# Where two tables in memory are filled from, and the order of work in routing and projection

## The edit

A tile of 128 equal rows is kept on chip (`nothing`). `sent` and `back` are filled from it in 72 transfers of 128 rows (40 and 32), three in each pass of stage a's loop over segments (a pair of chunks), and no longer by two transfers ahead of the stage. In the routing stage the slots of batch 0 are computed before the choice of batch 1, the moments of batches 2 and 3 later, and TensorE's turns, logits and counts are reordered to match. In the projection TensorE turns a chunk two ahead, after the products of the present one, and ScalarE empties the next chunk's turned rows ahead of the copy of V. In both stages the square root is taken by ScalarE, followed by one reciprocal on DVE.

```diff
--- before.py
+++ after.py
...
@@ -153,6 +154,20 @@
         inverse_root(e, q, self.s_root, b, self.var[:, gs], self.rstd[:, gs], self.part[:, gs])
+    def act_root(self, e, q, b, eps):
+        gs = slice(b * TPB, (b + 1) * TPB)
+        q.wait_ge(self.s_mv, gs.stop - 1)
+        e.activation(self.var[:, gs], self.mv[:, gs, 1], ACT.Sqrt, bias=eps[:, 0:1]).then_inc(*self.s_deviation.at(b))
+    def finish(self, e, q, b, minus, s_minus):
+        gs = slice(b * TPB, (b + 1) * TPB)
+        q.wait_ge(self.s_deviation, b)
+        e.reciprocal(self.rstd[:, gs], self.var[:, gs]).then_inc(*self.s_root.at((b, 3)))
+        self.ready(q, b)
+        e.scalar_tensor_tensor(minus[:, gs], self.mv[:, gs, 0], -1.0, self.rstd[:, gs], ALU.mult, ALU.mult).then_inc(*s_minus.at(b))
...
@@ -1120,6 +1136,7 @@
     def sync(self, e, q):
+        self.fill.begin(q)
         self.load(e, 0)
...
@@ -1130,6 +1147,7 @@
                 self.get_rows(e, q, s - 2)
+            self.fill.piece(e, s)
             if s < self.nseg:
...
@@ -1188,6 +1206,8 @@
         k = self.k
+        self.home.fill.begin(q)
+        self.home.fill.rest(e, self.pieces)
         e.dma_start(self.gw[:], k["L0_ffn_gate_w"]).then_inc(*self.l_gate.at("w"))
...
@@ -1218,8 +1238,7 @@
         q.wait_ge(self.s_token)
-        for signal, key in self.home.empty:
-            q.wait_ge(signal, key)
+        self.home.fill.ready(q)
         for b in range(NB):
...
@@ -1272,6 +1291,14 @@
+    def pe_turn(self, e, q, n):
+        if n >= 2:
+            q.wait_ge(self.s_columns, n - 2)
+        q.wait_ge(self.s_xn, 4 * n + 3)
+        for j in range(4):
+            t = e.transpose(self.c.bank(n % 2)[:, j * P:(j + 1) * P], self.xn[:, 4 * n + j, 0:D], self.c.ident[:])
+        t.then_inc(*self.s_turned.at(n))
     def pe_logits(self, e, q, n):
...
@@ -1295,18 +1322,16 @@
         c = self.c
-        for n in range(NTILE // 4 + 4):
-            if n < NTILE // 4:
-                if n >= 2:
-                    q.wait_ge(self.s_columns, n - 2)
-                q.wait_ge(self.s_xn, 4 * n + 3)
-                for j in range(4):
-                    t = e.transpose(c.bank(n % 2)[:, j * P:(j + 1) * P], self.xn[:, 4 * n + j, 0:D], c.ident[:])
-                t.then_inc(*self.s_turned.at(n))
-            if 1 <= n <= NTILE // 4:
-                self.pe_logits(e, q, n - 1)
-            if n >= 4 and n % 2 == 0:
-                self.pe_counts(e, q, n // 2 - 2)
+        self.pe_turn(e, q, 0)
+        self.pe_turn(e, q, 1)
+        for b in range(NB):
+            self.pe_logits(e, q, 2 * b)
+            self.pe_logits(e, q, 2 * b + 1)
+            if b + 1 < NB:
+                self.pe_turn(e, q, 2 * b + 2)
+            self.pe_counts(e, q, b)
+            if b + 1 < NB:
+                self.pe_turn(e, q, 2 * b + 3)
         q.wait_ge(self.s_route, ("pos", NB - 1))
...
@@ -1318,12 +1343,12 @@
-    def dve_norm(self, e, q, b):
-        gs = slice(b * TPB, (b + 1) * TPB)
-        self.norm.batch(e, q, self.X, lambda q, b: q.wait_ge(self.x_loaded[b], "x"), b)
-        self.norm.ready(q, b)
-        e.scalar_tensor_tensor(self.minus[:, gs], self.norm.mv[:, gs, 0], -1.0, self.norm.rstd[:, gs], ALU.mult,
-                               ALU.mult).then_inc(*self.s_minus.at(b))
+    def dve_moments(self, e, q, b):
+        q.wait_ge(self.x_loaded[b], "x")
+        self.norm.moments(e, q, self.X, range(b * TPB, (b + 1) * TPB))
+    def dve_finish(self, e, q, b):
+        self.norm.finish(e, q, b, self.minus, self.s_minus)
...
@@ -1377,14 +1402,21 @@
         c, r, gate = self.c, self.s_route, self.home.gate
-        for b in range(NB + 2):
-            if b < NB:
-                self.dve_norm(e, q, b)
-            if b >= 2:
-                self.dve_slots(e, q, b - 2)
-            if 1 <= b <= NB:
-                q.wait_ge(self.l_gate, "token")
-                self.dve_choose(e, q, b - 1)
+        for b in range(2):
+            self.dve_moments(e, q, b)
+            self.dve_finish(e, q, b)
+        q.wait_ge(self.l_gate, "token")
+        self.dve_choose(e, q, 0)
+        self.dve_slots(e, q, 0)
+        self.dve_choose(e, q, 1)
+        self.dve_moments(e, q, 2)
+        self.dve_finish(e, q, 2)
+        self.dve_slots(e, q, 1)
+        self.dve_moments(e, q, 3)
+        self.dve_finish(e, q, 3)
+        for b in range(2, NB):
+            self.dve_choose(e, q, b)
+            self.dve_slots(e, q, b)
         q.wait_ge(self.s_exp, NB - 1)
...
@@ -1407,16 +1439,29 @@
+    def act_turned(self, e, q, n):
+        q.wait_ge(self.s_turned, n)
+        if n >= 2:
+            q.wait_ge(self.s_logits, n - 2)
+        e.activation(self.xnT[n % 2][:], self.c.bank(n % 2), ACT.Copy).then_inc(*self.s_columns.at(n))
     def scalar(self, e, q):
         c = self.c
-        self.act_rows(e, q, 0)
-        for n in range(NTILE // 4):
-            if n + 1 < NTILE // 4:
-                self.act_rows(e, q, n + 1)
-            q.wait_ge(self.s_turned, n)
-            if n >= 2:
-                q.wait_ge(self.s_logits, n - 2)
-            e.activation(self.xnT[n % 2][:], c.bank(n % 2), ACT.Copy).then_inc(*self.s_columns.at(n))
+        for b in range(2):
+            self.norm.act_root(e, q, b, c.eps)
+            if b == 0:
+                self.act_rows(e, q, 0)
+                self.act_rows(e, q, 1)
+        for b in range(NB):
+            self.act_turned(e, q, 2 * b)
+            self.act_turned(e, q, 2 * b + 1)
+            if b == 1:
+                self.norm.act_root(e, q, 2, c.eps)
+            if b + 1 < NB:
+                self.act_rows(e, q, 2 * b + 2)
+                self.act_rows(e, q, 2 * b + 3)
+            if b == 1:
+                self.norm.act_root(e, q, 3, c.eps)
         flat = lambda a, gs: a[:, gs, :].rearrange("p g e -> p (g e)")
...
@@ -1465,6 +1510,36 @@
         q.wait_ge(self.s_sum, b * TPB + TPB - 1)
+class Fill:
+    def __init__(self, c, sent, back, nothing, loaded):
+        self.loaded = loaded
+        self.s_sent, self.s_back = c.dma("s_sent_empty"), c.dma("s_back_empty")
+        self.nothing, tiles = nothing, lambda a: a.rearrange("(n p) d -> n p d", p=P)
+        self.jobs = [(self.s_sent, tiles(sent)[i]) for i in range(SLOTS // P)] + [(self.s_back, tiles(back)[i]) for i in range(NTILE)]
+    def begin(self, q):
+        q.wait_ge(*self.loaded)
+    def job(self, e, i):
+        signal, dst = self.jobs[i]
+        e.dma_start(dst, self.nothing[:, 0:dst.shape[1]]).then_inc(*signal.at(i))
+    def piece(self, e, s):
+        for i in range(3 * s, min(3 * s + 3, len(self.jobs))):
+            self.job(e, i)
+    def rest(self, e, pieces):
+        for i in range(3 * pieces, len(self.jobs)):
+            self.job(e, i)
+    def ready(self, q):
+        q.wait_ge(self.s_sent, SLOTS // P - 1)
+        q.wait_ge(self.s_back, len(self.jobs) - 1)
...
@@ -1544,22 +1619,21 @@
         self.pe_turn(e, q, 0)
+        self.pe_turn(e, q, 1)
         for n in range(last + 1):
-            if n < last:
-                self.pe_turn(e, q, n + 1)
             self.pe_qk(e, q, n)
             self.pe_v(e, q, n)
+            if n + 2 <= last:
+                self.pe_turn(e, q, n + 2)
...
     def dve_norm(self, e, q, b):
-        gs = slice(b * TPB, (b + 1) * TPB)
         if self.home:
             self.home.add(e, q, b)
-        self.norm.batch(e, q, self.X, lambda q, b: self.home and self.home.ready(q, b), b)
-        self.norm.ready(q, b)
-        e.scalar_tensor_tensor(self.minus[:, gs], self.norm.mv[:, gs, 0], -1.0, self.norm.rstd[:, gs], ALU.mult,
-                               ALU.mult).then_inc(*self.s_minus.at(b))
+            self.home.ready(q, b)
+        self.norm.moments(e, q, self.X, range(b * TPB, (b + 1) * TPB))
+        self.norm.finish(e, q, b, self.minus, self.s_minus)
...
@@ -1574,11 +1648,12 @@
         self.dve_norm(e, q, 0)
-        for b in range(NB):
-            if b + 1 < NB:
-                self.dve_norm(e, q, b + 1)
-            for i in range(4 * b, 4 * b + 4):
-                self.dve_rotate(e, q, i)
+        self.dve_norm(e, q, 1)
+        for n in range(NTILE // 4):
+            for z in range(2):
+                self.dve_rotate(e, q, 2 * n + z)
+            if n in (1, 3):
+                self.dve_norm(e, q, (n + 3) // 2)
...
@@ -1593,15 +1668,25 @@
         last = NTILE // 4 - 1
+        self.norm.act_root(e, q, 0, self.c.eps)
         self.act_rows(e, q, 0)
+        self.act_rows(e, q, 1)
+        self.norm.act_root(e, q, 1, self.c.eps)
+        self.act_turned(e, q, 0)
         for n in range(last + 1):
-            q.wait_ge(self.s_turned, n)
-            e.activation(self.xnT[:, n * BANK:(n + 1) * BANK], self.c.bank(n % 2), ACT.Copy).then_inc(*self.s_columns.at(n))
             if n < last:
-                self.act_rows(e, q, n + 1)
+                self.act_turned(e, q, n + 1)
+            if n + 2 <= last:
+                if n in (2, 4):
+                    self.norm.act_root(e, q, (n + 2) // 2, self.c.eps)
```

(31 more changed lines are left out.)

## What the kernel has to compute

```python
x = x + _L0_attn(layernorm(x))         # delta rule, 1024 steps in sequence
h = layernorm(x)
logits = h @ gate_w.T + gate_b         # 8 experts
idx, top = argmax(softmax(logits)), max(softmax(logits))
pos = cumsum(one_hot(idx))[own expert] - 1
keep = pos < 640                       # capacity of one expert
buf[idx, pos] = h                      # 8 x 640 slots of 128 values
eout = relu(buf @ w1 + b1) @ w2 + b2
x = x + eout[idx, pos] * top * keep
x = x + _L1_attn(layernorm(x))         # q, k, v, rotation of q and k, banded attention
...                                    # then two layers of local attention and gated FFN
```

## Where the time went without the edit

| | before |
|---|---|
| median of 3 runs | 4393.22 us |
| the profiled execution: own time / span | 4391.85 / 4390.1 us |
| busy DVE / PE / POOL / ACT | 78% / 75% / 53% / 51% |
| 0 to 110 us: DVE, PE busy; DMA share | 47.78, 47.10 us; 0.38 |
| 110 to 220 us: all five engines busy; DMA share, rate | 0.00 us; 0.56, 32 GB/s |
| 330 to 440 us (stage a): DVE busy; DMA share | 101.47 us; 0.07 |
| 2850 to 2900 us (routing): DVE, POOL, PE busy; DMA rate | 27.54, 17.79, 24.58 us; 211 GB/s |
| 3010 to 3080 us (projection): DVE, PE busy; granted clock | 38.03, 31.20 us; 0.71 |
| fill of `sent`, 2580 KB: issue to landing | 88.5 us |
| fill of `back`, 2048 KB: issue to landing | 147.1 us |

### Its profile

The page is one execution under the profiler, slowest core; times in us unless marked ns, Lnnn a source line. Parts: engine busy times, 40 slices in busy tenths (PEclk is TensorE's granted clock), DMA queues, the critical chain, the costliest instruction groups (busy, mean ns, idle before and its releaser), DMA issues. The chain is left out here.

```text
span 4390.1 us, 114022 instructions
## 1 busy us (share of the span) xinstructions
PE 3287.2 (75%) x45929; PEld 2784.5 (63%) x45929; DVE 3445.7 (78%) x7321; ACT 2219.4 (51%) x5280; POOL 2305.5 (53%) x2853
## 2 busy tenths in 40 slices
PE   4057777777777777777777777256899989988998
PEld 2056777777777777777777776244566646765775
DVE  4039999999999999999999999523788878865885
ACT  2034444444444444444444444222688869945982
POOL 0026767677676776766767667343101028815870
PEclk9578898888988888888888888568999989998999
DMA  3510111101111011110111101140000001101110
GB/s 74 32 29 22 39 29 34 33 23 39 29 34 33 23 37 31 34 33 23 36 32 34 34 23 34 41 121 29 1 2 2 2 20 36 37 20 29 38 40 25
DMA packets 156841, 139.17 MB, mean 32 GB/s; under 512 B 66068, under 2 KB 109152, under 8 KB 156058
## 3 DMA queue, kind: packets, MB, share of 16 engines
q1 hardware_dynamic: 154010, 129.17, 12.3%
q0 software_dynamic: 2304, 2.71, 0.2%
HBM read 100.78 MB, written 16.82 MB: 27 GB/s over the span
## 5 line engine op out<-in xcount | busy, mean ns | idle before, releaser
L1014 DVE TENSOR_REDUCE banks<-a_tmp 128x64 f32<-128x64 f32 (+14 forms) x960 | 669.3, 697 | 33.1
L466 PE MATMUL banks<-a_xseg,a_w_k 128*128 128x128 f32 x2048 | 303.4, 321 | 314.1 <-DVE a_wx L1021 164.6
L466 PEld LDWEIGHTS banks<-a_xseg,a_w_k 128*128 128x128 f32 x2048 | 297.4, 236 | 320.5 <-DVE a_wx L1021 170.6
L466 PE MATMUL banks<-a_xseg,a_w_v 128*128 128x128 f32 x2048 | 311.2, 326 | 111.2 <-DVE a_wx L1021 109.8
L466 PEld LDWEIGHTS banks<-a_xseg,a_w_v 128*128 128x128 f32 x2048 | 305.1, 241 | 117.1 <-DVE a_wx L1021 115.5
L793 POOL TENSOR_TENSOR a_w<-a_wx,a_a 128x160 f32<-128x160 f32 (+5 forms) x384 | 289.0, 753 | 148.8 <-DVE a_wx L1021 148.7
L1012 DVE TENSOR_TENSOR a_tmp<-a_w,banks 128x64 f32<-128x64 f32 (+8 forms) x576 | 346.4, 601 | 25.5 <-DVE a_w L1021 0.5
L793 POOL TENSOR_TENSOR a_wx<-a_w,a_a 128x128 f32<-128x128 f32 (+5 forms) x384 | 263.2, 685 | 157.2 <-DVE a_w L1021 154.5
L539 PE MATMUL banks<-a_wm,a_kt 64*64 64x64 f32 x8192 | 257.2, 221 | 98.8 <-ACT a_wm L670 98.8
L1012 DVE TENSOR_TENSOR a_tmp<-a_wx,banks 128x320 f32<-128x320 f32 (+5 forms) x384 | 315.7, 822 | 14.0 <-DVE a_wx L1021 0.8
L778 POOL TENSOR_TENSOR a_st<-a_st,a_ab 128x512 f32<-128x512 f32 x256 | 326.2, 1274 | 0.0
(11 more groups left out here) (306 smaller groups left out, 9163.4 us busy)
## 6 DMA issues: line engine op xcount, KB each, us to landing
a_ab<-decays SPq DMA_DIRECT2D x512, 128.0 KB, 3.1
d_Vs<-d_V SPq DMA_DIRECT2D x128, 128.0 KB, 2.4
sent<-const_nothing SPq DMA_DIRECT2D x1, 2580.0 KB, 88.5
b_xe<-sent SPq DMA_DIRECT2D x8, 322.5 KB, 3.2
a_xseg<-xn SPq DMA_DIRECT2D x32, 70.0 KB, 3.1
xn<-a_xnT SPq DMA_DIRECT2D x8, 256.0 KB, 2.6
back<-const_nothing SPq DMA_DIRECT2D x1, 2048.0 KB, 147.1
decays<-a_dc SPq DMA_DIRECT2D x128, 8.0 KB
```

Source lines behind the costliest of these rows:

```text
L466: t = e.matmul(b[:, m * SW:(m + 1) * SW].rearrange("p (b t) -> p b t", b=NB), self.wT[n][:, j, ct * P:(ct + 1) * P], xs[:, :, off:off + SE ...
L1014: e.tensor_reduce(sums[:, t - 1], prod, AX.X, ALU.add).then_inc(*step.at((g, t, "sum")))
```

## A guess before measuring

In each of three places something other than the busiest engine was taken to set the end: an idle wait before the delta rule, routing and projection. 4393 - 143 + 2 - 12 - 15 = 4225 us, range 4203 to 4245.

## Timing with the edit

Faster: a run takes 3.9% less time than it did.

The changed kernel takes 4219.66 us (median of 4 runs, 4213.54 to 4226.21) against 4392.76 us before, a ratio of 0.9608 with a 95% interval of 0.9591 to 0.9625. That is faster by 3.9%, 173 us, and within the range that was given. The profiled execution has a span of 4219.9 us.

What follows compares the result with a forecast made beforehand.

Steps and rivals of the forecast that it cites:

- the first load follow setup at once: Between setup and the delta rule: with the fills gone from the queue, the load follows setup directly; 143 us less.
- the spreading over the delta rule: Stage a: the 72 pieces spread over 24 segments should cost 0 to 5 us there; 2 us taken.
- Forecast 2 us: Stage a: cost of the 72 pieces, mostly waits for decay rows queued behind them; 0 to 5 us, 2 taken.
- The rival: Stage a: pieces take 147 us, all delaying decay rows; routing and projection lose 10 us; 4407 us; slower had chance 0.02.
- Forecast 12 us: Routing: earlier first scatter, nearly closed gap before the second batch and about even roots together save 12 us.
- as forecast (about 10): Routing: the first of the 32 scatters on POOL should start about 10 us earlier.
- the slots of batch 0 wait behind the choice of batch 1 and the moments of batch 2: Routing: these slots no longer wait so, helping the first scatter start about 10 us earlier.
- the gap of 4.2 us before the second batch should nearly close: Routing: the 4.2 us pause in the scatters ahead of the second batch should almost vanish.
- Forecast about even: Root on ScalarE: a table load against ten small DVE instructions, about even.
- turning two chunks ahead removes a round trip through ScalarE: Projection: chunks follow each other in about 8.5 us; each saves 1.9 us, 15 us in all.

## Review

### Why the prediction was right, and where it was not

**The main cause.** The 173 us are first of all one wait ahead of the delta rule. Two transfers that filled two tables with a constant row stood in the SP queue in front of the load of the first rows, and all five engines idled. Before, the first matmul came 143.8 us after setup's last work; after, it starts 1.7 us ahead of that work's end. That is 145.5 us, and setup itself was 3.0 us shorter in that trace, no more than it varies by itself: with equal setup code the first matmul came anywhere from 86.4 to 97.2 us. With nothing but the filling changed the kernel took 4242.11 us against 4385.74, a ratio of 0.9669 where the whole change has 0.9608: 3.3 of the 3.9%. The forecast had the first load follow setup at once and took 143 us away here; the step held. By the Trainium skill, "DMA: Bandwidth & Descriptors", section "Queues, rings and completion order", each DMA engine takes the descriptors of a queue in ring order; the traces agree, as the load was waited for 149.52 us behind the old fills, 38.74 us behind 72 fills from the chip and 3.99 us behind none.

**Place or source.** The forecast credited only the place, the spreading over the delta rule. Either is enough for most of it: with all 72 transfers from the chip in the old place the kernel took 4257.59 us, and 35 of the old 149 us remained; with the 72 spread but read from one row in HBM it took 4218.14 us, like the changed kernel. The slow part of the old fills was their source: from the one row the bytes moved at 31 GB/s in the two large transfers and at 34 GB/s in pieces, from the chip at 134. The tile on chip makes a piece land in 2.3 us instead of 5.9, which nobody waits for once the pieces are spread.

**The cost of the pieces.** Forecast 2 us for the 72 transfers inside the delta rule. It took 2603.30 us after and 2602.00 before, but 2601.36 with the filling alone changed and 2602.97 with all the filling ahead of it. The cost can't be told from zero. The rival, that the decay rows would queue behind the pieces and give back up to 147 us, did not occur even with pieces of 5.9 us.

**The routing.** Forecast 12 us, measured 9.7, one trace against one. The first scatter came 10.85 us earlier relative to the stage's first moments, as forecast (about 10). The reason given was right only in part. The forecast had the slots of batch 0 wait behind the choice of batch 1 and the moments of batch 2 on VectorE, but they stood ahead of that choice in the old order as well. What held them was TensorE's count for batch 0, which stood behind the turn of batch 2's rows. The kernel before:

```profile
2865.76 1.11 PE L1304 MATMUL banks<-k_ident,b_xn 128*128 128x128 f32 x4 [5.68 <-ACT b_xn L1407]
...
2869.37 0.17 DVE L1363 COPY b_base<-b_first 128x8 f32<-128x8 f32 x1 [5.40 <-PE banks L1294]
```

VectorE had done the moments and the root of batch 2 by 2864.0 us and then waited 5.40 us for the count. From the choice of batch 0 to its slots it was 11.6 us from start to start before and 2.7 after, 8.9 of the 10.85; the logits, no longer behind the turn of batch 1, gave the other 1.9. With VectorE's roots put back the first scatter moved by only 0.49 us, so the order made this gain; no run put the routing's order back alone. The step that failed is that the gap of 4.2 us before the second batch should nearly close: it fell to 1.78 us, but 3.92 us appeared ahead of the third batch, and the scatters as a whole took 44.93 us, where the old order had 43.74 and, with the filling alone changed, 44.65: nothing was gained there. ScalarE had been told to take the root of the last batch before it emptied the third batch's turned rows; with that one call moved the gap vanished in the one run made, and a stall of 11.0 us on VectorE (DVE) took its place ahead of the last batch. So a part of the gain is held back by waits that the profile puts down to nothing on the core; they came in all six traces with the routing in its new order, 2.3 to 11.0 us on one engine, and in neither of the two with the old order.

**The roots.** Forecast about even. With both stages' roots put back to VectorE, the first scatter came 0.49 us later: the step held in the routing. In the projection the 66.56 us beside the changed kernel's 66.46 hide a difference, as TensorE's granted clock was 0.84 there and 0.79 here; two other traces of the changed projection, at 0.83, took 63.51 and 63.82 us. By these traces the roots on ScalarE save about 3 us of the projection at like clocks, a gain that the forecast did not name. In the routing a table load and the root cost 1.6 us for the first batch, as the changed kernel's timeline shows, against 2.4 us for the small DVE instructions before:

```profile
2698.74 1.28 ACT L162 ACT_TABLE_LOAD   x1 [9.57 <-DVE b_mv L149]
...
2700.04 0.30 ACT L162 ACTIVATE b_var<-b_mv,k_eps 128x8 f32<-128x8 f32 x1
...
2700.37 0.20 DVE L168 RECIPROCAL b_rstd<-b_var 128x8 f32<-128x8 f32 x1 [1.73 <-ACT b_var L162]
```

**The projection.** The forecast was that turning two chunks ahead removes a round trip through ScalarE, 1.9 us a chunk and 15 in all; measured 12.7 us, 1.6 us a chunk (59.28 to 48.09 us over seven steps, 11.2) and 1.5 around them. The round trip through ScalarE was rightly seen, but what removed it was named wrongly. "Turning two chunks ahead" changes nothing: written out, TensorE's calls stand in the same sequence before and after (turn 0, turn 1, products 0, turn 2, products 1, ...). It is ScalarE that changed: it used to copy V of a chunk before it emptied the next chunk's turned rows, so the copy of V, the emptying, the next rows, their turn and the products formed a ring of 7.4 to 10.1 us, in which TensorE waited 2.70 us for the rows at each of six turns. With ScalarE's old order alone put back the stage took 77.76 us again, 11.30 of the 12.71, at a clock of 0.83; beside the two traces of the changed projection at 0.83, 63.51 and 63.82 us, it is 14 us. The size was less than forecast in this trace, but those two traces of the same projection code give 15.7 and 15.4 us against the kernel before (0.82), the forecast's 15. So the 2.3 us that are missing go with the lower clock of 0.79; no run set the clock. What is left in the stage is two steps in seven that stay long, 8.9 us each (8.5 and 8.9 in those two traces), as the addition of expert rows and the moments of batches 2 and 3 stand on DVE between chunks. The changed kernel's timeline at the second of them:

```profile
2910.16 3.60 PE L1605 MATMUL banks<-c_xnT,c_wqk 128*128 128x512 f32 x8
...
2910.24 3.20 DVE L1508 SCALAR_TENSOR_TENSOR x<-b_rows,b_gate,x 128x128 f32<-128x128 f32 x8
...
2913.47 1.64 DVE L146 BATCH_NORM_STATS2 c_stats<-x 128x6 f32<-128x128 f32 x8
...
2916.46 1.65 ACT L1666 ACTIVATE c_xn<-x,c_minus,c_rstd 128x128 f32<-128x128 f32 x4 [0.47 <-DVE c_minus L170]
...
2918.16 1.11 PE L1594 MATMUL banks<-k_ident,c_xn 128*128 128x128 f32 x4 [3.51 <-ACT c_xn L1666]
...
2919.07 4.85 PE L1605 MATMUL banks<-c_xnT,c_wqk 128*128 128x512 f32 x8
```

The total, 4219.66 us against 4225 forecast, owes its closeness partly to luck, to errors that cancel: routing and projection gave 4.6 us less, and the stretch ahead of the first matmul 5.5 us more, 3.0 of them from a setup that happened to be shorter.

### What to carry to other kernels

A stretch in which every engine idles while the DMA share stays up can be worth more than any reordering of their work, here 145.5 us beside 22: look for what stands in the queue ahead of the load that the next stage waits for, and move or spread what nobody needs yet. Before crediting a reordering, write out each engine's sequence of calls before and after; here TensorE's new loop in the projection was the old sequence in other words, and the gain lay on ScalarE. Compare two stages only at like granted clocks: equal times hid 3 us here. An in-order engine that is told to wait for a later batch holds up the ready work of the present one, but removing such a wait is a gain only if the next wait is not right behind it.

### What the runs showed of the hardware

Many reads of one row in HBM are slow: two transfers that read it 9,216 times in all moved 31 GB/s and kept TensorE waiting for 149.5 us, while the same destination rows written from 128 partitions on chip took 34.7 us to issue, at 134 GB/s. In pieces of 128 rows the landing was 5.9 us against 2.3, and the rate from the one row 34 GB/s, so the size of the transfers was not the cause.

A table load followed by the root took 1.28 us and then 0.30 us, with no pause between them.

The same code of the projection took 66.46 us in the changed kernel, 63.51 us with the filling ahead of the delta rule and 63.82 us with ScalarE's root of the last batch in the routing taken later. The times go with the granted clock. Two stretches of 20 us from the start of the projection, of the changed kernel (columns: stretch, its us, busy time and instructions of PE, PEld, which is TensorE's loading of weights, DVE, ACT, POOL, granted clock, DMA share, GB/s):

```profile
2872.00:2892.00 20.00, 12.88 (x35) 6.81 (x36) 10.46 (x50) 10.19 (x23) 2.52 (x2) 0.61 0.11 28
2892.00:2912.00 20.00, 16.49 (x59) 9.41 (x58) 14.02 (x40) 6.73 (x15) 7.64 (x6) 0.83 0.00 0
```

and of the kernel with the filling ahead:

```profile
2910.00:2930.00 20.00, 13.05 (x46) 7.62 (x47) 11.58 (x51) 10.19 (x23) 3.74 (x3) 0.70 0.10 25
2930.00:2950.00 20.00, 16.20 (x60) 8.97 (x58) 15.64 (x51) 6.73 (x15) 6.45 (x6) 0.91 0.00 0
```

Between the levels of 1.2 and 2.4 GHz, the first kernel had more of its products at the lower one (eight take 6.73 us there and 3.60 us at the upper one). Setup varied likewise: in kernels whose setup is the same, its 209 matmuls kept TensorE busy for 36.6 us in the shortest and 47.9 us in the longest, and the first matmul of the delta rule came between 86.4 and 97.2 us; differences of a few us between two totals are not to be given to a change without the stages.

The waits in the routing that the profile calls "remote", 2.3 to 11.0 us, are not explained. In the changed kernel and in the one with the last root later they fall in or just behind the stretch in which the loads of weights keep the DMA share near 1.0. The Trainium skill, "Runtime: NRT & Kernel Launch", section "Instruction fetch mechanics", says that an engine's instructions come over a DMA queue of its own in blocks of 16 KiB; the profile's row of such a queue fits the size:

```profile
q8 instruction: 363, 5.95, 0.6%
```

5.95 MB in 363 packets are 16.4 KB each. Whether a late block made the waits was not tried.
